# A quantized decoder layer: the offset of the attention codes taken out through sums of v, TensorE fed ahead of the attention product, and late weight integers on ScalarE

## The diff under test

Two products with v's tiles per batch half, 32 in all, 512 columns wide, place the sum of v over the keys in row 2b + half of a PSUM bank, and again 32 rows below. ScalarE copies the bank as bf16, VectorE puts what the rounding lost into the lower rows, and one product per pair, of these 128 rows with one column of `minus` repeated 256 times, takes the place of two. The unread products are now twice as many with half the columns, and stand also between the across-product and the first group. The integers of the late weights move from VectorE to ScalarE (after its 8th pair of groups), their casts to later groups, the transposes of the MLP weights from group 23 to 27, and their copies from ScalarE's pair 12 to pair 14.

```diff
-        minus = sb("minus", [P, N], BF16)
+        pick = sb("pick", [P, 143], BF16)
+        minus = sb("minus", [P, 2 * B], BF16)
...
             def keep_clock(n, bank):
-                for _ in range(n):
-                    mm(ps[:, bank, 0:N], ones_bf[:], minus[:])
+                for _ in range(2 * n):
+                    mm(ps[:, bank, 0:P], ones_bf[:], ones_bf[:])
...
-            pe.wait_ge(sem("exp_done"), B * DOT_UNITS + 2)
-            keep_clock(24, 1)
-            across(0, diag, 1)
-            pe.wait_ge(sem("attn_scale"), 1)
             pe.wait_ge(sem("cast_v"), GROUPS * len(QKV_CODE_DVE))
             pe.wait_ge(sem("cast_a"), GROUPS * (QKV_UNITS - len(QKV_CODE_DVE)) + 4)
+            pe.wait_ge(sem("ctx_ones"), 2)
+            pe.wait_ge(sem("y_ready_u"), B * DOT_UNITS + 1)
+            for row in range(2 * B):
+                b, half = row // 2, row % 2
+                for mc in range(2):
+                    last = mm(ps[:, 1, :], pick[:, 15 - row:143 - row],
+                              v_codes[:, 2 * b + mc, half * BANK:(half + 1) * BANK],
+                              row == 0 and mc == 0, row == 2 * B - 1 and mc == 1)
+            last.then_inc(sem("sums_ps"), 1)
+            pe.wait_ge(sem("exp_done"), B * DOT_UNITS + 2)
+            keep_clock(24, 2)
+            across(0, diag, 1)
+            keep_clock(20, 2)
+            pe.wait_ge(sem("attn_scale"), 1)
+            pe.wait_ge(sem("v_sums"), 1)
...
-                    for mc in range(2):
-                        mm(ps[:, bank, cols], v_codes[:, 2 * b + mc, pair * P:(pair + 1) * P], minus[:],
-                           mc == 0, False)
+                    row = 2 * b + pair // 4
+                    mm(ps[:, bank, cols], v_sums[:, (pair % 4) * P:(pair % 4 + 1) * P],
+                       minus[:, row:row + 1].to_broadcast((P, N)), True, False)
...                                                            # ScalarE, after the exponentials
+            act.wait_ge(sem("sums_ps"), 2)
+            sc.activation(v_sums, ps[:, 1, :], ACT.Copy).then_inc(sem("sums_kept"), 1)
+            def late_integers():
+                act.wait_ge(sem("late_max"), 4)
...
+                sc.activation(w_out_i..., w_out_f..., ACT.Copy, scale=i4[:, 3:4]).then_inc(sem("w_out_i"), 1)
+                sc.activation(w1_i..., w1_f..., ACT.Copy, scale=i2w[:, 0:1]).then_inc(sem("mlp_i"), 1)
+                sc.activation(w2_i, w2_f, ACT.Copy, scale=i2w[:, 1:2]).then_inc(sem("mlp_i"), 1)
...
-                if nth == 12:
+                if nth == 7:
+                    late_integers()
+                if nth == 14:
                     act.wait_ge(sem("mlp_T_ps"), 1)
...                                                            # VectorE
-            across(col("m"), 1, diag, 0, col("x"), 1)
+            across_send(col("m"), 1, diag, 1)
+            dve.wait_ge(sem("sums_kept"), 2)
+            ve.tensor_tensor(v_sums[32:64], ps[32:64, 1, :], v_sums[32:64], ALU.subtract).then_inc(sem("v_sums"), 1)
+            across_take(1, 0, col("x"))
...
                 if grp == 13:
...
-                    ts(w_out_i, w_out_f, i4[:, 3:4], None, ALU.mult).then_inc(sem("w_out_i"), 1)
-                    link(ve.reciprocal(i2w[:], s2w[:]))
-                if grp == 15:
+                    ve.reciprocal(i2w[:], s2w[:]).then_inc(sem("late_max"), 1)
+                if grp == 21:
                     dve.wait_ge(sem("w_out_i"), 1)
                     ve.tensor_copy(w_out_codes, w_out_i).then_inc(sem("w_out_codes"), 1)
-                    ts(w1_i, w1_f, i2w[:, 0:1], None, ALU.mult).then_inc(sem("mlp_i"), 1)
-                if grp == 17:
-                    ts(w2_i, w2_f, i2w[:, 1:2], None, ALU.mult).then_inc(sem("mlp_i"), 1)
-                    dve.wait_ge(sem("mlp_i"), 1)
+                if grp == 22:
+                    dve.wait_ge(sem("mlp_i"), 2)
                     ve.tensor_copy(w1_n, w1_i)
-                if grp == 19:
+                if grp == 23:
...
-                if grp == 23:                                  # TensorE, transposes of the MLP weights
+                if grp == 27:
```

More of the change, by code:

```diff
@@ L195, in decoder_layer @@
                      bv_fine[:].bitcast(I16).rearrange("p (u n) -> p u n", n=UNIT)]
-        bk_sel = sb("bk_sel", [B, B, D])
+        bk_wide = sb("bk_wide", [P, B * D])
+        bk_sel = bk_wide[0:B].rearrange("p (b d) -> p b d", d=D)
+        v_sums = bk_wide[:].bitcast(BF16)[:, 0:BANK]
         bkv = sb("bkv", [B, 2, D])
@@ L368, in _ @@
             pl.memset(ones_bf[:], 1.0)
-            pl.memset(minus[:], -OFFSET)
             pl.memset(ident[:], 0.0)
@@ L404, in _ @@
             pl.tensor_tensor(col("temp_raw"), col("p"), col("2k"), ALU.mult).then_inc(sem("temp_raw"), 1)
+            link(pl.memset(pick[:], 0.0))
+            pl.memset(pick[:, 15:16], 1.0)
+            pl.memset(pick[:, 47:48], 1.0)
+            link(pl.memset(minus[:], 0.0))
+            link(pl.affine_select(out=minus[:], in_=minus[:], compare_op=ALU.not_equal, fill=-OFFSET,
+                                  base=0, pattern=[[-1, 2 * B]], channel_multiplier=1))
+            pl.affine_select(out=minus[:], in_=minus[:], compare_op=ALU.not_equal, fill=-OFFSET,
+                             base=-32, pattern=[[-1, 2 * B]], channel_multiplier=1).then_inc(sem("ctx_ones"), 1)
             pool.wait_ge(sem("xbv_ready"), 1)
@@ L535, in sums_of_ctx @@
                 mm(ps[0:B, 7, D:2 * D], cs_col, xw_T[:, 1], True, False)
-                mm(ps[0:B, 7, D:2 * D], s512[:], bkv[0:1, 1], False, True).then_inc(sem("cs_r2_ps"), 1)
+                mm(ps[0:B, 7, D:2 * D], s512[:], bkv[0:1, 1], False, True).then_inc(sem("sums_ps"), 1)
             def a1_main(half, b):
@@ L559, in ctx_work @@
                 if n == 36:
-                    pe.wait_ge(sem("cs_r2"), 1)
+                    pe.wait_ge(sem("sums_kept"), 1)
                     a1_bias(0)
@@ L739, in _ @@
             across_bf(6)
+            pe.wait_ge(sem("mlp_T"), 1)
             keep_clock(20, 7)
@@ L883, in ctx_evictions @@
                 if n == 30:
-                    act.wait_ge(sem("cs_r2_ps"), 1)
+                    act.wait_ge(sem("sums_ps"), 1)
                     sc.activation(cs_r2[:].rearrange("p k d -> p (k d)"), ps[0:B, 7, 0:2 * D], ACT.Copy)\
-                        .then_inc(sem("cs_r2"), 1)
+                        .then_inc(sem("sums_kept"), 1)
                 if n == 45:
@@ L971, in _ @@
                     ins.then_inc(sem("exp_done"), 1)
+            act.wait_ge(sem("sums_ps"), 2)
+            sc.activation(v_sums, ps[:, 1, :], ACT.Copy).then_inc(sem("sums_kept"), 1)
+            def late_integers():
+                act.wait_ge(sem("late_max"), 4)
+                for last in range(B * GROUPS - FINE_RING, B * GROUPS):
+                    act.wait_ge(sem(f"transposed{last % FINE_RING}"), 16 + 16 * (last // FINE_RING))
+                sc.activation(w_out_i.rearrange("p j d -> p (j d)"), w_out_f.rearrange("p j d -> p (j d)"), ACT.Copy,
+                              scale=i4[:, 3:4]).then_inc(sem("w_out_i"), 1)
+                sc.activation(w1_i.rearrange("p j d -> p (j d)"), w1_f.rearrange("p j d -> p (j d)"), ACT.Copy,
+                              scale=i2w[:, 0:1]).then_inc(sem("mlp_i"), 1)
+                sc.activation(w2_i, w2_f, ACT.Copy, scale=i2w[:, 1:2]).then_inc(sem("mlp_i"), 1)
             act.wait_ge(sem("fine"), B * DOT_UNITS + 4)
@@ L1418, in late_weights @@
                 if grp == 13:
-                    for last in range(B * GROUPS - FINE_RING, B * GROUPS):
-                        dve.wait_ge(sem(f"transposed{last % FINE_RING}"), 16 + 16 * (last // FINE_RING))
                     link(ts(s2w[:], x6[:, 4:6], 1.0 / 127, TINY, ALU.mult, ALU.max))
-                    ts(w_out_i, w_out_f, i4[:, 3:4], None, ALU.mult).then_inc(sem("w_out_i"), 1)
-                    link(ve.reciprocal(i2w[:], s2w[:]))
-                if grp == 15:
+                    ve.reciprocal(i2w[:], s2w[:]).then_inc(sem("late_max"), 1)
+                if grp == 21:
                     dve.wait_ge(sem("w_out_i"), 1)
                     ve.tensor_copy(w_out_codes, w_out_i).then_inc(sem("w_out_codes"), 1)
-                    ts(w1_i, w1_f, i2w[:, 0:1], None, ALU.mult).then_inc(sem("mlp_i"), 1)
-                if grp == 17:
-                    ts(w2_i, w2_f, i2w[:, 1:2], None, ALU.mult).then_inc(sem("mlp_i"), 1)
-                    dve.wait_ge(sem("mlp_i"), 1)
+                if grp == 22:
+                    dve.wait_ge(sem("mlp_i"), 2)
                     ve.tensor_copy(w1_n, w1_i)
-                if grp == 19:
-                    dve.wait_ge(sem("mlp_i"), 2)
+                if grp == 23:
                     ve.tensor_copy(w2_n, w2_i).then_inc(sem("mlp_codes"), 1)
```

## The computation

```python
qkv = fq_floor(fq_floor(h) @ fq_round(w_qkv))
q, k, v = jnp.split(qkv, 3, axis=-1)
dots = fq_floor(jnp.einsum('bhnd,bhmd->bhnm', q, k) * temp)
attn = fq_floor(jax.nn.softmax(dots, axis=-1))    # fq_floor: one power-of-two scale for the whole tensor
out = jnp.einsum('bhnm,bhmd->bhnd', attn, v)
out = fq_floor(fq_floor(out) @ fq_round(w_out))
...
def _sym_quantize(w):                              # W1, W2 of the MLP
    scale = jnp.maximum(jnp.max(jnp.abs(w)) / 127.0, 1e-08)
    return jnp.clip(jnp.round(w / scale), -127.0, 127.0), scale
```

## Baseline

| what | value |
|---|---|
| median time; profiled execution; its span | 462.2 us; 462.34 us; 460.6 us |
| busy: DVE, ACT, PE, POOL | 88%, 75%, 58%, 31% |
| last exponential read out (ACT) | 302.62 us |
| across-product of the row sums on PE | 304.06 us, 0.50 us |
| first codes of the stage (DVE L1090) | 305.87 us |
| first product of the stage (PE) | 306.77 us |
| end of the last fold (L1443), start of L1460 | 351.94 us, 351.96 us |
| last group's products start their last four | 352.38 us |
| d_max of the last bank, two halves (DVE) | 353.22 to 354.51 us |
| DVE at L1396 to L1400, from row sums to scale | 303.13 to 305.82 us |

### Its profile

How to read it: one execution, slowest core, us unless ns; L and a number is a source line. 1 busy time by engine, 2 the same in 40 slices (tenths; PEclk the granted TensorE clock), 3 DMA queues, 4 the chain that set the end, 5 groups by cost and what they waited for, 6 DMA issues and landing times.

```text
span 460.6 us, 7277 instructions
## 1 busy us (share of the span) xinstructions
PE 267.8 (58%) x1800; PEld 126.0 (27%) x1807; DVE 406.2 (88%) x1293; ACT 345.9 (75%) x789; POOL 144.8 (31%) x321
## 2 busy tenths in 40 slices
PE   5688986876677733333323333179997767164371
PEld 3564432332222210000000000033343655051260
DVE  5868998879699999999999999858977986987977
ACT  2599966788999946999999999926676845537233
POOL 2400000001000001999999999970000004530010
PEclk9989997989655555555555555569999997679596
DMA  7600000000444421799899998790002200000002
GB/s 269 160 1 1 1 0 1 24 23 24 176 165 179 186 110 50 161 202 200 200 201 201 204 208 183 137 212 18 1 0 73 85 1 0 1 0 1 0 1 92
DMA packets 84249, 43.24 MB, mean 94 GB/s; under 512 B 69095, under 2 KB 74487, under 8 KB 84090
## 3 DMA queue, kind: packets, MB, share of 16 engines
q1 hardware_dynamic: 82650, 42.69, 36.6%
q10 hardware_dynamic: 1568, 0.21, 0.3%
HBM read 7.75 MB, written 1.58 MB: 20 GB/s over the span
## 4 chain that ended last, share of the span: by engine, by line
DVE 36%; ACT 27%; PE 19%; issue 15%; ACTq 2%; DMA 1%; DVEq 0%; SPq 0%
ACT mem L968 20%; PE ps L471 18%; DVE mem L1090 6%; DVE mem L1250 4%; DVE d_max L1093 4%; DVE mem L1513 3%; DVE m L1650 2%; ACT mem L902 2%; DVE m L1651 2%; ACT mem L938 1%; ACTq L968 1%; DMA mem<-in_x 1%; DVE c L1089 1%; DVE mem L1301 1%; DVE mem L1520 1%
## 5 line engine op out<-in xcount | busy, mean ns | idle before, releaser
L471 PE MATMUL ps<-mem 64*128 64x256 bf16 (+5 forms) x1182 | 179.2, 352 | 113.9 <-DVE row_max L1342 80.0
L968 ACT ACTIVATE mem<-mem,neg_max 128x256 f32<-128x256 int16 x256 | 125.8, 494 | 9.2 <-DVE neg_max L1089 9.2
L471 PEld LDWEIGHTS ps<-mem 64*128 64x128 bf16 (+3 forms) x1188 | 66.2, 118 | 219.0 <-DVE row_max L1342 108.5
L1342 DVE CUSTOM_DVE_ANT_0 mem<-ps,fold,c 128x256 int16<-128x256 f32 x256 | 110.8, 470 | 0.2 <-DVE fold L1090 0.2
L429 POOL TENSOR_SCALAR mem<-mem,r_now 128x256 int16<-128x256 f32 x176 | 81.4, 482 | 76.9 <-DVE r_now L1089 76.8
L471 PE MATMUL ps<-minus,ones_bf 128*128 128x256 bf16 x266 | 38.6, 314 | 32.5 <-DVE m L1651 9.8
L1250 DVE TENSOR_TENSOR mem<-mem 128x1024 bf16<-128x1024 bf16 x76 | 49.7, 685 | 6.3 <-ACT mem L902 3.7
L918 ACT ACTIVATE mem<-ps,c 128x1024 bf16<-128x1024 f32 x48 | 48.3, 1296 | 1.6 <-PE ps L471 1.6
L968 ACT ACTIVATION_READ_ACCUMULATOR mem<-mem,neg_max x256 | 48.3, 189 | 0.0
L938 ACT ACTIVATE mem<-ps,c 128x1024 int16<-128x1024 f32 x32 | 36.2, 1209 | 11.6 <-DVEq L1285 6.2
L471 PEld LDWEIGHTS ps<-minus,ones_bf 128*128 128x128 bf16 x266 | 29.6, 113 | 40.7 <-DVE m L1651 10.2
(11 more groups left out here) (205 smaller groups left out, 358.6 us busy)
## 6 DMA issues: line engine op xcount, KB each, us to landing
mem<-mem SPq DMA_DIRECT2D x64, 256.0 KB, 2.3
mem<-in_L_attn_w_qkv SPq DMA_DIRECT2D x1, 1536.0 KB, 8.4
mem<-in_x SPq DMA_DIRECT2D x4, 256.0 KB, 4.5
mem<-in_x SPq DMA_DIRECT2D x1, 1024.0 KB, 5.5
out<-mem SPq DMA_DIRECT2D x4, 256.0 KB, 2.2
xattn_matrix<-mem SPq DMA_DIRECT2D x1, 512.0 KB
mem<-in_L_attn_w_out SPq DMA_DIRECT2D x1, 512.0 KB, 4.5
mem<-in_L_ffn_W SPq DMA_DIRECT2D x2, 256.0 KB, 4.8
```

Source lines behind the costliest of these rows:

```text
L471: return te.matmul(o_, l_, r_, start=start, stop=stop)
L968: ins = sc.activation(e_ring[:, u % 4, pos], y_ring[:, u % 4, pos], ACT.Exp, scale=scale_reg, bias=neg_max[:, u % 4, pos:pos + 1], accum_o ...
L1342: ins = ve.tensor_tensor_reduce(y_ring[:, slot, pos], ps[:, 2 * slot + pos // 2, (pos % 2) * N:(pos % 2 + 1) * N], shift, col("g_dots"), - ...
```

## Forecast, written ahead of the run

TensorE bounds the attention product and alone would give 9 us, but VectorE takes over: 33.7 us from group 6 end the last fold near 348.3 instead of 351.9 us. Gain 3.3 us: 458.8 us, between 455.8 and 462.0 us.

## Measured

The kernel now needs 1.5% less time.

The changed kernel takes 454.22 us (median of 4 runs, 453.11 to 456.57), against 461.67 us for the kernel before, measured beside it. The ratio is 0.9849, with a 95% interval of 0.9819 to 0.9879: 7.0 us less (7.45 us between the two medians). The profiled execution is the slowest of the four, 456.57 us with a span of 454.8 us.

The account below looks back on a forecast made before the run.

Parts of the forecast that it names:

- What one product less is worth on TensorE: Attention product: dropping one of six products brings a group from 1.33 to about 1.11 us, 7 us less over 32 groups.
- What the early clock is worth: Start of the attention product: sum products in idle time bring the clock up before the first group, sparing another 2 us.
- VectorE takes over as the limit: Attention product from group 6: codes, folds, late weights and gaps on VectorE make 33.7 us; last fold ends near 348.3 us.
- Group 6 near 314.6 us, as now: Attention product's first six groups: VectorE has some 3 us of maxima and diagonals, so reaches group 6 near 314.6 us.
- The integers moved to ScalarE: Late weights' integers, 0.75 us and two smaller ones, leave VectorE, counted in its 33.7 us; ScalarE has slack for them.
- 0.3 us in front of the scale: Before the attention product: correcting the sums on VectorE costs perhaps 0.3 us in front of the scale.
- The way to the other side, a clock that stays at 0.50 through the sums: Before the first group: sums take 12 us, unread products 4.5 us; time about 463.7 us; slower by over 0.3%: 0.09.

## Looking back

### Why the prediction was wrong

The time fell by 7.0 us, to 454.22 us; the prediction was a fall of 3.3 us, to 458.8 us, with 455.8 us as the lower end of its range. The direction was right, the size was half of what came. The gain comes from TensorE, which sets the pace of the stage: it has five products per pair instead of six, at the upper clock from the first pair on, and the stage from the first product to the last fold took 37.1 us instead of 45.2 us.

- **What one product less is worth on TensorE: right.** The prediction read 0.67 us for a pair of six products, expected 1.11 us a group instead of 1.33 us and so 7 us less. Measured: 0.55 us a pair, 1.11 us a group. With the second offset product put back alone, everything else as changed, the kernel took 460.72 us, 6.5 us more, and the stage from the first product to the last fold 43.0 us instead of 37.1 us; TensorE was busy for 41.23 us instead of 34.75 us over the same 60 pairs. This is the main cause of the gain, but it needs the early clock beside it, as the next step shows.
- **What the early clock is worth: right in the stage with six products, wrong as a size for the changed kernel.** The prediction gave 2 us to a clock that is up before the first group. In the kernel before the granted clock was 0.50 (1.2 GHz) for the first 5.5 to 6 us of the stage; in the changed one it is 1.00 (2.4 GHz) from 296 us, after TensorE has worked on the sum products from 292 us, and with the old count of products that shortened the stage by 2.1 us. With five products per pair and a cold start (30 of the 32 sum products and the unread ones behind the across-product left out together) the clock stayed at 0.50 for some 15 us, the stage took 42.6 us, and the kernel 458.87 us, 4.6 us more than the changed one. So the two parts of the change are not a sum of two prices. The early clock without the dropped product brought 0.1% (ratio 0.9987, and 1 lies in its interval), the dropped product without the early clock 0.5% (0.9946), both together 1.5% (0.9849). Why the clock stayed low so much longer with five products than the 5.5 to 6 us with six is open. The Trainium skill ("TensorE: Matmul & The Clock Gate", "What's actually happening") says that the number of products run at the lower clock varies between runs of one kernel. The cold kernel's runs fit that, with spans of 452.3 and 458.3 us at mean clocks of 0.726 and 0.711, but only the second has a trace.
- **VectorE takes over as the limit: this step failed.** The prediction had TensorE gain 9 us and VectorE keep all but 3.3 us of it: 26 codes at 0.75 us, 15 folds at 0.69 us and 1.5 us between instructions, 31.3 us. These are durations of single instructions, and VectorE's instructions overlap: a code follows the one before it after 0.66 us and a fold takes 0.60 us of the engine, so that two groups need 1.93 us, not 2.2 us. There are 14 folds, not 15: of the 16 pairs of groups the first only starts the maximum, and VectorE reads the last one from PSUM. The instructions come to 26 x 0.66 + 14 x 0.60 = 25.6 us, and nothing is to be added between them. The late weights, put at 2.4 us, took 2.2 us, which makes 27.8 us instead of 33.7 us. The kernel before showed the overlap too: two codes in 1.41 us. At 1.93 us for two groups VectorE is faster than TensorE, which needs 2.22 us. What shows that VectorE is not the limit: with 12 of the 14 folds left out, 6 us less work for VectorE in the stage, the time stayed at 454.92 us, and TensorE was busy for 34.65 of 35.11 us, as it is for 34.75 of 35.31 us with them. The Trainium skill ("VectorE: DVE Perf Modes", "The DRAIN you can't avoid") has it that an instruction of VectorE which nothing holds starts earlier than the flush behind the one before it would let it; the step of 0.66 us against a duration of 0.75 us agrees.
- **Group 6 near 314.6 us, as now: near by luck, and it carries little.** From there on the prediction counted VectorE's work. But in the kernel before, the codes of group 6 (the seventh of the stage) start at 313.51 us, and 314.58 us is group 7. In the changed kernel group 6 started at 314.24 us, as the whole way there is 0.7 us later. From there the last fold ended after 30.7 us instead of the 33.7 us forecast, of which VectorE spent 2.6 us waiting for ScalarE; the other 28.1 us are the 27.8 us of the sum by steps, within its rounding.
- **The integers moved to ScalarE: counted as a small gain, worth nothing that can be told.** With them on VectorE again the time was 454.81 us, and the stretch of 35.31 us took 35.44 us. VectorE had the room, and on ScalarE they made it wait 1.28 us instead.
- **0.3 us in front of the scale: near in size, partly in another place.** The way from the last exponential to the first product grew from 4.1 to 4.6 us. The correction of the sums delayed the first codes by only 0.15 us, as most of it ran while VectorE waited before (0.58 us); the other 0.3 us lie between the first codes and the first product. There the first codes took 1.05 us instead of 0.76 us, and why is open.
- **The way to the other side, a clock that stays at 0.50 through the sums: didn't happen.** The sum products took 8.7 us, not 12 us, and the clock rose between 294 and 296 us. The 0.19 us per 256 columns behind the 12 us was a mean over both clocks, as the clock was up for the last of the 24 unread products it was read from (granted clock 0.50 from 300 to 302 us, 0.92 from 302 to 304 us). At 0.50 a sum product took 0.43 us, so the 32 would have taken 13.7 us.
- **Behind the stage, not foreseen:** in the profiled execution 1.2 us of the gain was given back. The last products of the MLP took 5.30 us at a clock that began at 0.50, against 3.75 us at 1.00 before. The profiled executions with the second offset product, with the integers back and without the folds show the same (5.37, 5.37 and 5.33 us), the cold one 3.75 us. What decides the clock there, after nearly the same idle time of 2.8 to 2.9 us in all of them, is open; no run varied it alone.

Four stretches add up to the 5.8 us between the two profiled spans: up to the last exponential +0.7 us, from there to the first product +0.4 us, to the last fold -8.1 us, behind it +1.2 us. The medians differ by more because the profiled execution of the changed kernel is its slowest. The +0.7 us isn't put down to the change: kernels with the same work up to there reached that point between 301.89 and 303.98 us.

### What to carry to other kernels

Price an engine by the step from one instruction's start to the next in a row of like instructions, not by the mean duration: with instructions that overlap, a sum of durations makes a limit of an engine that isn't one. Where two engines are within 15% of each other, as here (1.93 and 2.22 us for two groups), that error decides the forecast. And when an idle engine can be given real work ahead of a stage that it bounds, count the work's own use and the clock that it brings as two terms, the second with a wide range, and test each with and without the other: here 0.1% and 0.5% alone became 1.5% together.

### What the runs showed of the hardware

- A product whose stationary operand has all 128 columns took half the time at twice the clock. Sum products of 512 columns started every 0.43 us at a granted clock of 0.50 and every 0.22 us at 1.00 (the long row of the changed kernel, cut before and behind the rise):

```profile
292.08 3.62 PE L482 MATMUL ps<-mem,pick 128*128 128x512 bf16 x8 [1.98 <-DVE row_max L1379]
...
295.88 4.48 PE L482 MATMUL ps<-mem,pick 128*128 128x512 bf16 x20
```

- One offset product of 256 columns was worth 0.21 us of a pair at 0.50 (pairs of six and five: 1.10 and 0.89 us) and 0.11 us at 1.00 (0.66 and 0.55 us). A whole pair of five gained a factor of only 1.6. By an estimate from these rows, its offset product and its four narrow ones, which run two by two, take three such times, and the 0.2 us that are left of the pair hardly depend on the clock.
- The moving operand may be one column repeated 256 times: a pair with two such products stepped by 0.66 us (308.22 to 308.88 us), a pair with two dense ones in the kernel before by 0.67 us (314.39 to 315.06 us).
- With TensorE busy without a gap from 307.25 us the clock stayed at 0.50 until about 322.8 us; in the kernel before, busy from 306.77 us, it rose at about 312.6 us (mean of 0.86 from 312 to 314 us). Each is one execution, and the cause of the difference is open.
- ScalarE's instructions lasted 1.15 us for the integers of 128 x 1024 and 0.72 us for 128 x 512, VectorE's 0.75 and 0.48 us.
